# Two moves in GpSimd's instruction order: the halo rows' normalization behind a later power, the keys' low part behind an earlier one

## The chip, the cores and the metric

The kernel runs on the eight cores of one Trainium2 chip. Each core computes 256 of the 2,048 rows of the sequence, with one neighbour row on either side (the halo, two rows), and no core waits for another. The metric is the device time of the slowest core, in microseconds (us).

## The reference, cut to what matters

Four residual layers run one after the other over `x` (2,048 rows of 256):

```python
x = x + L0_xattn(layernorm(x), ctx, lens)      # gathers normed context rows, decayed sums, one projection
x = x + L0_ffn(layernorm(x))                   # 256 -> 1024 -> 256, quantized, with two inner layer norms
x = x + L1_xattn(ctx, layernorm(x), mask)      # 8 heads of 32 over 1,601 keys, masked softmax
x = x + L1_ffn(layernorm(x))                   # 256 -> 1024, 3-tap convolution over rows, silu, 1024 -> 256
```

The second layer ends like this (`act_quant_fake` rounds to 8 bits by the row's largest value):

```python
h = gelu(bitlinear(h, w1, b1))                 # hidden, 1024 wide
h = layernorm(h, ln2_g, ln2_b)                 # (h - mean) * rsqrt(var + eps) * ln2_g + ln2_b
h = bitlinear(h, w2, b2)                       # quantize h, multiply, + b2
```

The third layer's queries are the layer norm of the result. The halo rows are needed because the last layer's convolution reaches one row to either side.

## The kernel before, in words

A core has 258 rows: tile 0 and tile 1 of 128 rows each, and tile 2, the halo, of 2 rows. Every engine runs its own list of instructions, written out by hand, and the lists meet only in semaphores. An engine waits at the head of its list, so whatever is listed behind a waiting instruction waits as well.

The second layer, tile by tile: TensorE multiplies, VectorE adds the bias (`hidden`, L858), ScalarE applies the gelu, the mean and the variance are summed up, and VectorE writes the variance `r2` (L874). GpSimd raises it to the power -0.5 (`rsqrt`, L381, the result is `rc2`). For the tiles 0 and 1 VectorE does the normalization: `gained` (L869) subtracts the mean and multiplies by `ln2_g`, `normed` (L879) multiplies by `rc2` and adds `ln2_b`, both 128x1024. For the halo GpSimd does it, in three passes over 2x1024: L423 (subtract, scale), L425 (times `ln2_g`) and L427 (plus `ln2_b`), each waiting for the one before it through the semaphore `w2h`. Then comes the quantization: the largest value (L886), its scale (L691, L693), ScalarE's rounding (L561), VectorE's `q2` (L901), TensorE's transposes (L1338), ScalarE's copy (L566), and the second product (L1351), which `second` (L907) adds to the rows. `row_norm` (L913 to L917) writes the variance `r3`, GpSimd's power gives `rp3`, and `queries` (L923, L925) the normed queries `zq`.

Queries and keys are split into bf16 parts so that bf16 products give float32 accuracy. For the queries VectorE does it in `query_parts` (L933 to L940): casts, and differences of two tensors. For the keys ScalarE makes the high and the middle part, and GpSimd the low part (L404, 100x1024), which the last two groups of key transposes on TensorE need (L1299). TensorE transposes the query parts (L1358, L1362), and ScalarE (L570) and VectorE (L945) copy them out.

Attention then runs in 17 units: eight heads of tile 0, eight of tile 1, and the halo before the last head of tile 1. In each unit TensorE makes the scores (L1451 and L1453), VectorE adds the mask and finds the extreme (L1108), ScalarE takes the exponentials (L603), TensorE transposes them (L1469), ScalarE copies (L612), and TensorE weighs the values (L1488). What is left of the second layer for tile 1 and for the halo lies between the units in lists of (unit, piece): on VectorE `quantized2(1)` at unit 1, `second(1)` and `row_norm(1)` at 4, `queries(1)` at 5, `query_parts(1)` at 6, `queries_turned(1)` at 8, the halo's largest value at 9, the clip of the third weight (L778) at 10. On TensorE the query parts of tile 1 come at 7.5, and unit 8 is the first of tile 1, whose first product needs ScalarE's copy L570, at unit 7. Where TensorE would wait, `keep_busy` (L1191) runs matmuls that nobody reads.

GpSimd's list around the change: the second weight's scaling (`weight_round(1)`, L399), the low key part, the power of tile 0's hidden norm, the mask in two passes (L408, L410), `X1b` in three (L416), the powers of tile 1's hidden norm, of tile 0's query norm and of the halo's hidden norm, the halo's three passes, the power of tile 1's query norm, and the third weight's scaling (`weight_round(2)`, L399 again, 128x2048).

The order of the powers is fixed by two counting semaphores. VectorE raises `var` with each variance, GpSimd raises `rstd` with each power, and `RSTD2, RSTD3 = (6, 7, 9), (8, 10, 11)` are the counts for hidden norm and query norm of tile 0, tile 1 and the halo.

Of the kernel before, what the change touches and what calls it, by code (L numbers as in the profile page):

```python
# [81 lines left out]
def build(nc, T, out_d):  # L82
    held = ExitStack()
    with held:
        def sb(name, *shape, dt=F32):
            return held.enter_context(nc.sbuf_tensor(name, [P, *shape], dt))
# [114 lines left out]
        nmean, gvar, r2 = (sb(n, NT) for n in ("nmean", "gvar", "r2"))  # L201
# [7 lines left out]
        am2, rc2, sc2, dq2 = (sb(n, NT) for n in ("am2", "rc2", "sc2", "dq2"))  # L209
# [5 lines left out]
        bn3, mv3, r3, rq3 = sb("bn3", NT, 6), sb("mv3", NT, 2), sb("r3", NT), sb("rq3", NT)  # L215
        rp3 = sb("rp3", NT)
# [44 lines left out]
        def semaphores(names):  # L261
            return {n: held.enter_context(nc.semaphore(n)) for n in names.split()}


        ld = semaphores("ld_c1 ld_decays ld_lens ld_x ld_win ld_gres ld_rowx ld_c2 ld_w0 ld_w1 ld_w2 ld_w3 ld_rowf ld_b1 ld_rowh "
                        "ld_k ld_kT ld_v ld_mrow ld_mflag ld_battn ld_conv ld_rest gather0 gather1 gather2 stored")
# [19 lines left out]
        RSTD2, RSTD3 = (6, 7, 9), (8, 10, 11)  # L286
# [9 lines left out]
        def heads(a):  # L296
            return a.rearrange("p t (h d) -> p t h d", d=DH)
# [58 lines left out]
        def _(pool):  # L356
# [21 lines left out]
            def rsqrt(i, out, var):  # L378

                pool.wait_ge(sem["var"], i)  # L380
                g.tensor_tensor(out, var, halfpow[0:out.shape[0], 0:out.shape[1]], ALU.pow).then_inc(sem["rstd"], 1)  # L381
# [15 lines left out]
            def weight_round(i):  # L397
                pool.wait_ge(sem["wrec"], i + 1)
                g.tensor_scalar(Wst[i], Wst[i], wrec[:, i:i + 1], ROUND, ALU.mult, ALU.add).then_inc(sem["wround_last"], 1)  # L399

            pool.wait_ge(sem["w16"], 1)
            weight_round(1)
            pool.wait_ge(sem["Km"], 2)
            g.tensor_tensor(Klow, heads(Krest[0:KW, :, :]), Kmiddle, ALU.subtract).then_inc(sem["Kl"], 1)  # L404
            pool.wait_ge(ld["ld_rowh"], 32)
            rsqrt(RSTD2[0], rc2[:, 0:1], r2[:, 0:1])
            pool.wait_ge(ld["ld_mrow"], 16)
            g.tensor_scalar(masktail[:, :], mtail_i[:, :], -1.0, -MASK_STEP, ALU.add, ALU.mult).then_inc(sem["g_step"], 1)  # L408
            pool.wait_ge(sem["g_step"], 2)
# [7 lines left out]
            rsqrt(RSTD2[1], rc2[:, 1:2], r2[:, 1:2])  # L417
            rsqrt(RSTD3[0], rp3[:, 0:1], r3[:, 0:1])
            rsqrt(RSTD2[HALO], rc2[0:2, HALO:NT], r2[0:2, HALO:NT])
            pool.wait_ge(sem["rstd"], RSTD2[HALO])  # L420
            pool.wait_ge(sem["t2"], 1)
            wh = w2[0:2, HALO % 2, :]
# [2 lines left out]
            g.tensor_tensor(wh, wh, ln2_g[0:2, :], ALU.mult).then_inc(sem["w2h"], 1)  # L425
            pool.wait_ge(sem["w2h"], 2)
            g.tensor_tensor(wh, wh, ln2_b[0:2, :], ALU.add).then_inc(sem["w2h"], 1)  # L427
            rsqrt(RSTD3[1], rp3[:, 1:2], r3[:, 1:2])
            weight_round(2)

            pool.wait_ge(sem["sc2"], NT)
# [30 lines left out]
        def _(act):  # L462
# [127 lines left out]
            def weights(nkt, kw):  # L590
# [22 lines left out]
                if nkt == KT:  # L613
                    for _, piece in between:
                        piece()
                    act.wait_ge(sem["QT_ps"], 1)
                    A.activation(QT[:, :, :], bank(2).rearrange("p (k n) -> p k n", k=DK), ACT.Copy).then_inc(sem["QT"], 1)
                    between = []
# [57 lines left out]
        def _(dve):  # L676
# [401 lines left out]
            def scores(nkt, kw):  # L1078
# [12 lines left out]
                if nkt == KT:  # L1091
                    for _, piece in between:
                        piece()
                    between = []
                    dve.wait_ge(sem["rest_mask"], 1)
# [89 lines left out]
        def _(pe):  # L1185
# [228 lines left out]
            def attend(nkt, kw):  # L1414
# [6 lines left out]
                if nkt == KT:  # L1421
                    for _, piece in between:
                        piece()
                    between = []

                    pe.wait_ge(sem["QA"], TILES)
                    pe.wait_ge(sem["X2"], NT)
                    for t in range(TILES):
                        for k in range(DK):
                            last = TR(bank(2)[:, k * ROWS + t * P:k * ROWS + (t + 1) * P], zq[:, t, k * P:(k + 1) * P], ident)  # L1430
                    last.then_inc(sem["QT_ps"], 1)
                    pe.wait_ge(sem["QT"], 1)
                    pe.wait_ge(sem["rest_mask"], 1)
# [206 lines left out]
```

## Time and profile before

| | before |
|---|---|
| median of 3 runs | 141.39 us (140.82 to 142.30) |
| profiled execution | 141.63 us |
| span of its slowest core (core 3) | 139.1 us |
| spans of the eight cores | 134.1 to 139.1 us |
| busy: PE, PEld, DVE, ACT, POOL | 75%, 52%, 68%, 53%, 29% |

The profiled execution's own time stands beside the span of its slowest core; the span runs from the first to the last instruction on that core, and 2.53 us lie around it. PE is TensorE's matmuls, PEld its weight loads, DVE VectorE, ACT ScalarE, POOL GpSimd. The page of the profile also shows the span in 40 slices of about 3.5 us each, in tenths; PEclk is the clock that TensorE was granted, 9 being 90% of full speed or more:

```
PE   0135717994099388489979999899999858888990
DVE  0758070689979888996817949937685468699940
POOL 6004752302047771109904303003990020000000
PEclk9999975799758968965589999999999999999999
```

In a row of the timeline the first number is the start, in us from the start of the span, the second the duration, then engine, line, operation, what it writes and reads, the shapes, and in brackets how long the engine had been idle and what ended that. Durations of GpSimd instructions contain the time in which they were held up.

### The profile page before, as it was taken

What the parts mean: (1) busy time and instruction counts of PE and PEld (TensorE: products, weight loads), DVE (VectorE), ACT (ScalarE), POOL (GpSimd) and SP (SyncE); (2) the same over time, 40 slices, a digit from 0 to 9 for tenths busy, and PEclk for the clock granted to TensorE, in tenths of its full rate; (3) what the DMA queues carried; (4) which work ended last, traced back from release to release, by engine and by line L of the source; (5) the groups of instructions that cost most, each with busy time, mean ns of one, the idle gap of its engine ahead of it and who ended that gap; (6) DMA issues with size and microseconds to landing.
All of it is one profiled execution on the core that took longest, in us unless ns stands there. A gap on an engine that the chain in (4) does not pass through costs nothing.

```text
span 139.1 us, 2413 instructions; the slowest of 8 cores (134.1 to 139.1 us)
## 1 busy us (share of the span) xinstructions
PE 103.8 (75%) x856; PEld 71.9 (52%) x856; DVE 94.6 (68%) x271; ACT 73.6 (53%) x141; POOL 40.5 (29%) x65
## 2 busy tenths in 40 slices
PE   0135717994099388489979999899999858888990
PEld 0124215543044377375756677566757457766760
DVE  0758070689979888996817949937685468699940
ACT  0000536649969667995473575943545411566460
POOL 6004752302047771109904303003990020000000
PEclk9999975799758968965589999999999999999999
DMA  3658741999999940000000000000000000000002
GB/s 86 132 123 227 164 174 21 268 261 137 182 309 257 226 162 0 0 0 7 0 0 0 0 0 7 0 0 0 5 0 0 0 0 5 2 0 0 0 14 85
DMA packets 7910, 9.93 MB, mean 71 GB/s; under 512 B 1828, under 2 KB 6852, under 8 KB 7892
## 3 DMA queue, kind: packets, MB, share of 16 engines
q1 hardware_dynamic: 5556, 8.14, 24.0%
q10 hardware_dynamic: 2144, 0.98, 3.2%
q0 software_dynamic: 192, 0.59, 1.2%
q8 instruction: 9, 0.15, 0.4%
q14 instruction: 9, 0.07, 0.2%
HBM read 9.44 MB, written 0.26 MB: 70 GB/s over the span
## 4 chain that ended last, share of the span: by engine, by line
PE 35%; DVE 24%; issue 12%; DMA 8%; ACT 8%; POOL 5%; ACTq 4%; POOLq 0%; DVEq 0%
DMA row_d<-in_g_init 8%; PE banks L1191 5%; PE banks L1488 4%; PE banks L1252 3%; PE banks L1469 3%; PE banks L1267 3%; PE banks L1453 2%; POOL row_h L456 2%; PE banks L1451 2%; ACTq L470 2%; POOL rc L381 2%; DVE arena L879 2%; PE banks L1325 2%; ACT arena L549 2%; DVE am L886 2%
## 5 line engine op out<-in xcount | busy, mean ns | idle before, releaser
L1191 PE MATMUL banks<-ones 128*128 128x128 bf16 x248 | 19.4, 237 | 6.1 <-DVE arena L879 2.1
L1191 PEld LDWEIGHTS banks<-ones 128*128 128x128 bf16 x248 | 16.4, 107 | 8.5 <-DVE arena L879 2.3
L1488 PE MATMUL banks<-arena,V 100*32 100x128 f32 x128 | 16.9, 275 | 0.1
L612 ACT ACTIVATE arena<-banks 100x512 f32<-100x512 f32 (+1 forms) x17 | 9.7, 572 | 13.5 <-PE banks L1469 13.4
L1488 PEld LDWEIGHTS banks<-arena,V 100*32 100x32 f32 x128 | 12.7, 109 | 3.1 <-issue 3.0
L381 POOL TENSOR_TENSOR rc<-r,halfpow 128x1 f32<-128x1 f32 (+3 forms) x6 | 5.9, 977 | 27.9 <-DVE r L874 10.7
L603 ACT ACTIVATE arena<-arena,mn 128x400 f32<-128x400 f32 (+1 forms) x17 | 10.6, 624 | 6.1 <-DVE mn L1108 6.1
L1108 DVE CUSTOM_DVE_ANT_0 arena<-banks,masktail 128x400 f32<-128x400 f32 (+1 forms) x17 | 9.6, 565 | 5.7 <-PE banks L1453 5.2
L1469 PE MATMUL banks<-ident,arena 128*100 128x128 f32 (+1 forms) x68 | 11.2, 288 | 0.0
L496 ACT ACT_TABLE_LOAD x1 | 1.3, 1283 | 15.6 <-issue 15.6
L1469 PEld LDWEIGHTS banks<-ident,arena 128*100 128x100 f32 (+1 forms) x68 | 7.0, 134 | 3.6 <-issue 2.0
L399 POOL TENSOR_SCALAR staged<-staged,wrec 128x2048 f32<-128x2048 f32 x3 | 5.9, 1972 | 7.5 <-DVE wrec L769 7.5
L1451 PE MATMUL banks<-KA,QA 128*128 128x400 bf16 x16 | 6.2, 385 | 0.0
L1453 PE MATMUL banks<-KB,QB 64*128 64x400 bf16 x16 | 6.1, 383 | 0.0
L384 POOL DMA_INDIRECT arena<-in_ctx,idx x3 | 3.1, 1028 | 9.7 <-DVE idx L740 9.2
L381 POOL TENSOR_TENSOR rp<-r,halfpow 128x1 f32<-128x1 f32 (+1 forms) x3 | 1.6, 544 | 14.3 <-DVE r L917 14.3
L480 ACT ACTIVATE W<-staged 128x2048 bf16<-128x2048 f32 x3 | 5.7, 1893 | 0.0
L1252 PE MATMUL banks<-arena 128*128 128x256 f32 (+1 forms) x12 | 4.6, 555 | 0.8 <-ACT arena L516 0.8
L858 DVE SCALAR_TENSOR_TENSOR arena<-banks,dq,row_h 128x512 f32<-128x512 f32 (+1 forms) x6 | 4.3, 744 | 1.1 <-PE banks L1325 1.1
L637 ACT ACTIVATE undo<-banks 128x128 f32<-128x128 f32 (+1 forms) x3 | 0.7, 245 | 7.8 <-PE banks L1520 7.8
L907 DVE SCALAR_TENSOR_TENSOR XB<-banks,dq,X1b 128x256 f32<-128x256 f32 (+1 forms) x3 | 1.4, 480 | 4.9 <-PE banks L1351 4.9
L1559 PE MATMUL banks<-arena,row_h 128*128 128x256 f32 x18 | 4.5, 383 | 0.4 <-DVE arena L1125 0.4
(237 smaller groups left out, 251.9 us busy)
## 6 DMA issues: line engine op xcount, KB each, us to landing
staged<-in_w SPq DMA_DIRECT2D x4, 1024.0 KB, 18.7
row_h<-in_b SPq DMA_DIRECT2D x1, 512.0 KB, 13.3
row_h<-in_ln_g SPq DMA_DIRECT2D x1, 512.0 KB, 13.7
row_h<-in_ln_b SPq DMA_DIRECT2D x1, 512.0 KB, 16.2
Krow<-in_k SPq DMA_DIRECT2D x1, 400.0 KB
V<-in_v SPq DMA_DIRECT2D x1, 400.0 KB
KTtail<-in_kT SPq DMA_DIRECT2D x1, 400.0 KB, 22.1
X<-in_x SPq DMA_DIRECT2D x1, 384.0 KB, 5.0
```

The source lines that it names most:

```text
L381: g.tensor_tensor(out, var, halfpow[0:out.shape[0], 0:out.shape[1]], ALU.pow).then_inc(sem["rstd"], 1)
L399: g.tensor_scalar(Wst[i], Wst[i], wrec[:, i:i + 1], ROUND, ALU.mult, ALU.add).then_inc(sem["wround_last"], 1)
L480: A.activation(W16[i][:, :], Wst[i][:, :], ACT.Abs, accum_out=asum[:, i:i + 1]).then_inc(sem["wabs"], 1)
L603: A.activation(Ex[0:n, u % 2, :], Sc[0:n, u % 2, :], ACT.Exp, bias=mn[0:n, u:u + 1], scale=-1.0, accum_out=esum[0:n, u:u + 1]).then_inc(se ...
L612: A.activation(ET[0:kw, i % 2, 0:b - a, 0:n], bank(4 + i % 2)[0:kw, 0:(b - a) * P].rearrange("p (a n) -> p a n", n=P)[:, :, 0:n], ACT.Copy ...
L1108: V_.tensor_tensor_reduce(Sc[0:n, u % 2, a * kw:b * kw], bank(i % 2)[0:n, 0:(b - a) * kw], mask[0:n, a * kw:b * kw], 1.0, 3.0e38, ALU.add, ...
L1191: M(bank(i)[:, 0:P], ones16[:, :], ones16[:, :], start=True, stop=True)
L1252: M(psX[t][0:n, :], zT0[:, k, cols[t]], WinT[:, k, :], start=k == 0, stop=False)
L1451: M(o, QA[:, t, h, :], KA[:, h, :], start=True, stop=False)
L1453: last = M(o, QB[r, t, h // 2, :], KB[r, h // 2, :], start=False, stop=True)
L1469: last = TR(bank(4 + i % 2)[0:kw, (j - a) * P:(j - a) * P + n], Ex[0:n, u % 2, j * kw:(j + 1) * kw], ident[0:n, 0:n])
L1488: last = M(o, v[:, h * DH:(h + 1) * DH], ET[0:kw, i % 2, j - a, :], start=first, stop=final)
```

## The change

The power of tile 0's hidden norm, with the wait for the rows `ln2_g` and `ln2_b`, now stands ahead of the low key part, and the power of tile 1's query norm ahead of the halo's three passes. No instruction is added or taken away, and no wait.

```diff
             weight_round(1)
+            pool.wait_ge(ld["ld_rowh"], 32)
+            rsqrt(RSTD2[0], rc2[:, 0:1], r2[:, 0:1])
             pool.wait_ge(sem["Km"], 2)
             g.tensor_tensor(Klow, heads(Krest[0:KW, :, :]), Kmiddle, ALU.subtract).then_inc(sem["Kl"], 1)
-            pool.wait_ge(ld["ld_rowh"], 32)
-            rsqrt(RSTD2[0], rc2[:, 0:1], r2[:, 0:1])
             pool.wait_ge(ld["ld_mrow"], 16)
...
             rsqrt(RSTD2[HALO], rc2[0:2, HALO:NT], r2[0:2, HALO:NT])
+            rsqrt(RSTD3[1], rp3[:, 1:2], r3[:, 1:2])
             pool.wait_ge(sem["rstd"], RSTD2[HALO])
             pool.wait_ge(sem["t2"], 1)
...
             g.tensor_tensor(wh, wh, ln2_b[0:2, :], ALU.add).then_inc(sem["w2h"], 1)
-            rsqrt(RSTD3[1], rp3[:, 1:2], r3[:, 1:2])
             weight_round(2)
```

## Rows read from the trace of the kernel before

**Rows 1.** Spans and mean granted clock of two cores.
```profile
core 0: 137.4 us, clock 0.949
...
core 3: 139.1 us, clock 0.900
```

**Rows 2.** The chain of waits of core 3: start, us, what.
```profile
46.84 1.50 DVE arena L879
```

**Rows 3.** Timeline of core 3, GpSimd, 42 to 49 us.
```profile
42.09 2.13 POOL L404 TENSOR_TENSOR arena<-arena 100x1024 bf16<-100x1024 f32 x1
45.78 0.86 POOL L381 TENSOR_TENSOR rc<-r,halfpow 128x1 f32<-128x1 f32 x1 [1.55 <-DVE r L874]
46.73 0.52 POOL L408 TENSOR_SCALAR masktail<-mtail_i 128x400 f32<-128x400 int32 x1
47.36 1.43 POOL L410 TENSOR_SCALAR masktail<-masktail,nbattn 128x400 f32<-128x400 f32 x1
```

**Rows 4.** Timeline of core 3, VectorE, both instructions of L879.
```profile
46.84 1.48 DVE L879 SCALAR_TENSOR_TENSOR arena<-arena,rc,row_h 128x1024 f32<-128x1024 f32 x1
...
57.16 1.26 DVE L879 SCALAR_TENSOR_TENSOR arena<-arena,rc,row_h 128x1024 f32<-128x1024 f32 x1
```

**Rows 5.** Waits of core 3: us in total, times, longest us.
```profile
POOL rc L381 <- DVE r L874: 10.7, 3, 5.2
```

**Rows 6.** Timeline of core 3, GpSimd, 63 to 78 us.
```profile
63.39 1.18 POOL L423 TENSOR_SCALAR arena<-arena,nmean,rc 2x1024 f32<-2x1024 f32 x1
64.65 2.34 POOL L425 TENSOR_TENSOR arena<-arena,row_h 2x1024 f32<-2x1024 f32 x1
67.07 2.68 POOL L427 TENSOR_TENSOR arena<-arena,row_h 2x1024 f32<-2x1024 f32 x1
75.05 0.55 POOL L381 TENSOR_TENSOR rp<-r,halfpow 128x1 f32<-128x1 f32 x1 [5.30 <-DVE r L917]
75.59 1.97 POOL L399 TENSOR_SCALAR staged<-staged,wrec 128x2048 f32<-128x2048 f32 x1
```

**Rows 7.** Timeline of core 3, VectorE, L901 and L925 of both tiles.
```profile
51.27 0.69 DVE L901 TENSOR_SCALAR q<-arena 128x1024 bf16<-128x1024 f32 x1 [0.56 <-ACT arena L561]
...
58.65 0.41 DVE L925 TENSOR_SCALAR arena<-XB,mv,rq 128x256 f32<-128x256 f32 x1
...
64.78 2.77 DVE L901 TENSOR_SCALAR q<-arena 128x1024 bf16<-128x1024 f32 x1
...
75.82 1.88 DVE L925 TENSOR_SCALAR arena<-XB,mv,rq 128x256 f32<-128x256 f32 x1
```

**Rows 8.** Timeline of core 0, VectorE and GpSimd, the second tile's L901.
```profile
65.97 1.07 DVE L901 TENSOR_SCALAR q<-arena 128x1024 bf16<-128x1024 f32 x1
...
66.56 2.68 POOL L425 TENSOR_TENSOR arena<-arena,row_h 2x1024 f32<-2x1024 f32 x1
```

**Rows 9.** Timeline of core 3, VectorE, 78 to 80.4 us, the second tile's query parts.
```profile
78.11 0.42 DVE L933 CAST QPa<-arena 128x512 bf16<-128x512 f32 x1
78.56 0.43 DVE L935 TENSOR_TENSOR qrest<-arena,QPa 128x256 f32<-128x256 f32 x1
79.02 0.43 DVE L937 CAST QPa<-qrest 128x512 bf16<-128x512 f32 x1
...
79.56 0.42 DVE L940 TENSOR_TENSOR QPb<-qrest,QPa 128x256 bf16<-128x256 f32 x1
79.90 0.57 DVE L1108 CUSTOM_DVE_ANT_0 arena<-banks,masktail 128x400 f32<-128x400 f32 x1
```

**Rows 10.** Timeline of core 3, ScalarE and TensorE, from the query copy on.
```profile
81.61 1.01 ACT L570 ACTIVATE QA<-banks 128x1024 bf16<-128x1024 bf16 x1
...
82.98 0.33 PE L1451 MATMUL banks<-KA,QA 128*128 128x400 bf16 x1
```

**Rows 11.** Core 3 around 66 us: a window (the ninth column, 0.50, is PEclk); L1451.
```profile
66.00:68.00 2.00, 2.00 (x13) 1.41 (x13) 2.00 (x4) 0.00 (x0) 1.92 (x2) 0.50 0.00 0
...
65.77 0.54 PE L1451 MATMUL banks<-KA,QA 128*128 128x400 bf16 x1
```

## The prediction before the run

> **What bounds the kernel now.** I read the cores' spans first: the slowest core, core 3, takes 139.1 us, while core 0 takes 137.4 [rows 1]. The profiled execution took 141.63 us, so 2.53 lie around its span; it is 0.24 above the median of 141.39, and I add to 141.63. The page's second part then shows TensorE busy in nearly all slices of the second half, and the chain of waits runs there from one unit of attention to the next on TensorE. Before that, the chain runs through VectorE: the first tile's hidden norm (L879) at 46.84 is a link of it [rows 2]. So VectorE's delays count directly until about 60 us, and from 73 us only where they make TensorE wait. GpSimd is 29% busy; what it costs the others is the question here.
>
> **How GpSimd and VectorE hold each other.** L408 started at 46.73, 0.11 ahead of L879, and L879 took 1.48 where the same form took 1.26 later: held 0.22, to 47.06, which is 0.19 before L408's recorded end. L410, of L408's size, took 1.43 against 0.52, and ended with L879 [rows 3, 4]. So a VectorE instruction with two inputs in SBUF and a GpSimd pass exclude each other, and the first to start goes through. The same holds for VectorE's one-input passes: L901 took 2.77 beside L425, against 0.69 alone, and L925 1.88 beside L399, against 0.41 [rows 6, 7]. On core 0 L901 had only L423's tail to wait for (1.07), went in between two passes, and L425 behind it took 2.68 against 2.34 [rows 6, 8]. A hold thus lasts until about 0.19 before the holder's recorded end, and then the one that asked first follows.
>
> **Part one: the low key part behind the first power.** Nothing is removed. The power at 45.78 waited 1.55 us for VectorE with the low part already done [rows 3], so it is not earlier. It ends at 46.64, and in L408's place, at 46.73, the low part L404 now starts: 2.13 us, to 48.86, letting go at 48.67. L879 asks at 46.84, as now, and ends at 48.67 + 1.26 = 49.93 instead of 46.84 + 1.48 = 48.32: +1.6 on the chain. Behind L404 the two mask passes and the three X1b passes come 2 us later, and now lie beside the weight clip and the first quantization, both one-input passes: I add 0.3, half of one L408, bounds 0 and 0.5. They still finish before the second power, since GpSimd's 10.7 us of waiting before three such powers [rows 5] leave about 3.9 for the second, once 1.55 and the longest, 5.2, are taken off. The keys' last transposes on TensorE (L1299) now wait for 48.86; L879's end is later than that, and the filler matmuls behind them fill time that TensorE spent waiting anyway. Part one: +1.9; from -0.2 (L404 doesn't hold L879, and L408's 0.22 goes) to +2.4.
>
> **Part two, what it frees.** The three passes no longer run beside L901, which took 2.77 on core 3: 2.08 of VectorE come free there, on three more cores as well. Core 0 had no such stall, and its span is only 1.7 shorter [rows 1, 8]; so the slowest core can gain at most 1.7, as core 0 is next. In core 3 TensorE ran at a granted clock of 0.50 (the 1.2 GHz level) without a gap there [rows 11], so much of L901's delay was covered. I take -0.8, bounds 0 and -1.7. The second query norm itself does not move: GpSimd had been idle 5.30 us before that power, waiting for VectorE [rows 6].
>
> **Part two, what it adds.** Behind that power (75.05 + 0.55 = 75.60) follow L423, L425, L427 and only then L399. On core 3's clock times, without part one's shift:
> L423 runs 75.65 to 76.83 and holds L925 until 76.64; L925 ends at 77.05, 0.65 earlier than now.
> L425 runs 77.0 to 79.34. VectorE's unit-5 score, which reads PSUM, goes beside it; then the cast L933 asks at about 77.5, is held to 79.15 and ends at 79.57.
> L427 has asked since 79.42 and runs to 81.85, so L935, with two SBUF inputs, is held to 81.66 and ends at 82.09.
> L399 asks at 81.9, behind L935 but ahead of L937, and runs to 84.0; the cast L937 is held to 83.8.
> From L937's start to L940's end it takes 0.96 [rows 9], so L940 ends at 84.76 instead of 79.98: +4.8.
> Behind L940 on VectorE stands unit 6's score (L1108), which now starts 0.08 before L940's end. ScalarE needs it for unit 6's exponentials, which stand ahead of the copy L570 of the second tile's queries, and TensorE's first product of tile two, L1451 at 82.98, needs that copy, 0.36 after its end [rows 10]. Filler matmuls cover that 0.36, and behind the copy they are over, so no cover is left: the 4.8 go through to TensorE, which has no later slack to give them back. GpSimd's round of the third weight ends at 84.0, before unit 6's score starts, and the clip that waits for it stands units behind; the halo's maximum, too, finds its rows done at 81.85. So nothing else is late. No DMA is moved.
> No row shows a cast beside a GpSimd pass. Its lower bound is no hold: L933 ends at 77.9, L935 is held to 79.15, L937 is done at 80.05, and L940, held by L427 to 81.6, ends at 82.0: +2.0. I take 4.8, because the casts' 0.43 for 512 elements beside L901's 0.69 for 1,024 [rows 7, 9] is the pace of the one-input passes that are held.
> The Trainium skill bears on this unseen step. Its page "SBUF — State Buffer", section "Who interferes with whom", says that copy, cast and tensor_scalar can all enter the two-port modes and so contend with GpSimd; by it the casts are held and the sum stays at 4.8, without it it would be 2.0.
>
> **TensorE's clock.** TensorE now stands still for some 4 us after 81 us. At the clock of 0.50 L1451 took 0.54, at full clock 0.33 [rows 10, 11]. If the clock falls after the gap, a unit's two products lose 0.4, and its transposes and weighing perhaps as much again. I take +0.5 for part of a unit, bounds 0 and 2.2 (nearly three units).
>
> **Sum.** 141.63 + 1.9 + 4.8 - 0.8 + 0.5 = 148.0 us.
>
> **Rivals.**
> Casts not held: 141.63 + 1.9 + 2.0 - 0.8 + 0.5 = 145.2. For it: no row shows one held; against: their pace.
> Clock: the stall throws TensorE back to 0.50 for several units and the freed L901 gives nothing on the slowest core: 141.63 + 2.4 + 4.8 + 2.2 = 151.0. For it: core 3's long low stretch; against: TensorE has been at full clock since 73 us, and filler stands ahead of L1451.
> Only part one counts: passes and query parts interleave so that unit 6's score is not late. 141.63 + 1.9 - 0.8 = 142.7. Against it: L399 alone already held L925 for 1.47.
> VectorE first: L879 starts before L404, which then waits; part one becomes -0.2 and the sum 148.0 - 1.9 - 0.2 = 145.9. It decides within 0.11 us, and L408 was first. The Trainium skill, in the same section of "SBUF — State Buffer", says that the order of issue and not the shape of the operation decides who waits; the trace agrees (1.43 for L410, 1.48 for L879).
> Faster: the freed L901 is the whole effect. L404 yields to L879 (-0.2), the query parts stay inside 0.36 at L1451, and the slowest core gains the full 1.7: 141.63 - 1.7 - 0.2 = 139.7. It decides at L940's end: above 80.3 the gain is eaten from there.
>
> **How the numbers follow.** Forecast 0.63 (its own range 146.3 to 149.8), casts not held 0.12, clock 0.11, only part one 0.07, VectorE first 0.04, faster 0.03. The likeliest is 148.0 us. 144.6 to 150.6 leaves out part one alone, the faster case and half of the clock case, 0.16. A measurement of this kernel tells about 1% from no change, 1.4 us: 142.7 lies just at that, so faster 0.03, within 1% 0.05, slower 0.92.
>
> **What would show it.** In the profile after: L404 starting behind the power and L879 at about 3.1 us; L901 of the second tile at 0.69; L423, L425 and L427 behind the power of L381 with L925 at about 1.2; L933 and L935 at about 2 and 2.5; L937 at about 2.1; L570 4 to 5 us later after L907 than now. The prediction is wrong if L879 stays under 1.6, if the casts stay at 0.43, or if TensorE's first product of tile two comes no later after L907 than it does now.

## The result and the profile after

The changed kernel took 153.11 us, the median of four runs (152.31 to 156.33), beside 141.10 for the kernel before on the same chip: a ratio of 1.0885 with a 95% interval of 1.0725 to 1.1045. It is slower by 12 us, 2.5 us beyond the upper end of the predicted range. The profiled execution took 152.81 us; the span of its slowest core, now core 5, is 149.8 where core 3 had 139.1 [rows 1]. The times of kernels here are medians of all runs, while a ratio with an interval leaves out runs in a slower state, in which the cores of one die, or the whole run, lag behind.

The first view is the page's: the span's line and the 40 slices of about 3.7 us.

```profile
span 149.8 us, 2413 instructions; the slowest of 8 cores (142.6 to 149.8 us)
PE   0138379950971986688991999999999995789890
DVE  0766624799798897982899456322569377598951
POOL 6005913020509902010498011000496001000000
PEclk9999955998576599999997555555999999999998
```

There is a run of fives in PEclk, in the slices 23 to 28 (82 to 105 us), where the kernel before has nines; TensorE is busy all through it. To price the parts I cut each core's span at four instructions that start on VectorE: L879 of the first tile, and L907 of the first tile, the second and the halo. Each column below is the difference of two starts in the timeline; "to L879" counts from the start of the span, "rest" to its end.

| | to L879 | to tile 0's L907 | to tile 1's | to the halo's | rest | span |
|---|---|---|---|---|---|---|
| before, core 3 | 46.84 | 8.73 | 18.05 | 19.81 | 45.67 | 139.1 |
| before, core 0 | 49.41 | 8.22 | 14.43 | 19.80 | 45.54 | 137.4 |
| after, core 5 | 45.98 | 11.00 | 14.58 | 32.17 | 46.07 | 149.8 |
| after, all | 44.83-51.09 | 10.24-11.51 | 14.46-14.67 | 24.86-32.17 | 45.63-46.45 | 142.6-149.8 |

From core 3 before to core 5 after: -0.86 + 2.27 - 3.47 + 12.36 + 0.40 = 10.7. The fourth column is the one to explain.

GpSimd on core 5 after, in its timeline (the rows that answer to [rows 3, 6]; the halo's passes are L424, L426 and L428 here, the low part L406):

```profile
44.92 0.85 POOL L381 TENSOR_TENSOR rc<-r,halfpow 128x1 f32<-128x1 f32 x1 [3.75 <-DVE r L874]
45.75 2.12 POOL L406 TENSOR_TENSOR arena<-arena 100x1024 bf16<-100x1024 f32 x1
...
72.99 0.55 POOL L381 TENSOR_TENSOR rp<-r,halfpow 128x1 f32<-128x1 f32 x1 [8.30 <-DVE r L917]
73.54 1.18 POOL L424 TENSOR_SCALAR arena<-arena,nmean,rc 2x1024 f32<-2x1024 f32 x1
74.81 2.34 POOL L426 TENSOR_TENSOR arena<-arena,row_h 2x1024 f32<-2x1024 f32 x1
77.22 2.41 POOL L428 TENSOR_TENSOR arena<-arena,row_h 2x1024 f32<-2x1024 f32 x1
79.63 2.13 POOL L399 TENSOR_SCALAR staged<-staged,wrec 128x2048 f32<-128x2048 f32 x1
```

And VectorE there (answering to [rows 4, 7, 9]):

```profile
45.98 2.97 DVE L879 SCALAR_TENSOR_TENSOR arena<-arena,rc,row_h 128x1024 f32<-128x1024 f32 x1
51.90 1.22 DVE L901 TENSOR_SCALAR q<-arena 128x1024 bf16<-128x1024 f32 x1 [0.60 <-ACT arena L561]
...
65.46 0.69 DVE L901 TENSOR_SCALAR q<-arena 128x1024 bf16<-128x1024 f32 x1
...
73.77 1.10 DVE L925 TENSOR_SCALAR arena<-XB,mv,rq 128x256 f32<-128x256 f32 x1
...
75.28 2.15 DVE L933 CAST QPa<-arena 128x512 bf16<-128x512 f32 x1
77.47 2.45 DVE L935 TENSOR_TENSOR qrest<-arena,QPa 128x256 f32<-128x256 f32 x1
79.96 2.08 DVE L937 CAST QPa<-qrest 128x512 bf16<-128x512 f32 x1
...
82.16 0.41 DVE L940 TENSOR_TENSOR QPb<-qrest,QPa 128x256 bf16<-128x256 f32 x1
```

Read the two lists side by side, by end times. L406 ends at 47.87, and L879, which asked in between, at 48.95, 1.08 later. L426 ends at 77.15 and the cast L933 at 77.43; L428 at 79.63 and L935 at 79.92; L399 at 81.76 and L937 at 82.04. Each instruction of VectorE ends a little after the pass that held it, and instructions and passes alternate. The holds are the same on all eight cores within 0.03 us. L901 of the second tile, held for 2.08 in [rows 7], is bare, which means that nothing held it.

From L907 of the second tile to L940's end it takes 11.01 us, before 6.36: 4.65 more. The next lines show what that does to TensorE on core 5. Before, on core 3, the products L1451 started 2.11 us apart at this place (82.98, 85.09, 87.20), and L1488 took 1.06. The first two lines are core 3 before, the others core 5 after:

```profile
85.09 0.34 PE L1451 MATMUL banks<-KA,QA 128*128 128x400 bf16 x1
...
87.20 0.34 PE L1451 MATMUL banks<-KA,QA 128*128 128x400 bf16 x1
...
82.10 1.03 PE L1358 MATMUL banks<-ident,QPa 128*128 128x128 bf16 x8 [3.22 <-DVE QPa L937]
...
86.16 0.54 PE L1451 MATMUL banks<-KA,QA 128*128 128x400 bf16 x1
...
89.95 0.52 PE L1451 MATMUL banks<-KA,QA 128*128 128x400 bf16 x1
...
91.86 1.92 PE L1488 MATMUL banks<-arena,V 100*32 100x128 f32 x8
93.71 0.52 PE L1451 MATMUL banks<-KA,QA 128*128 128x400 bf16 x1
```

TensorE stood still for 3.22 us ahead of the query parts (L1358), waiting for the cast L937, and afterwards a unit takes 3.76 (93.71 - 89.95) instead of 2.11. The windows of cores 5 and 6 say why (start, end and length in us; busy time of PE, PEld, DVE, ACT, POOL; the number behind these is the granted clock):

```profile
80.00:82.00 2.00, 0.00 (x0) 0.00 (x0) 2.00 (x2) 0.00 (x0) 1.75 (x1) 0.62 0.00 0
82.00:84.00 2.00, 1.90 (x15) 1.64 (x16) 1.96 (x8) 0.91 (x3) 0.00 (x0) 0.50 0.00 0
84.00:86.00 2.00, 2.00 (x14) 1.47 (x13) 0.02 (x1) 1.82 (x4) 0.00 (x0) 0.50 0.00 0
...
92.00:94.00 2.00, 2.00 (x9) 1.21 (x8) 1.47 (x2) 2.00 (x4) 0.00 (x0) 0.50 0.00 0
...
102.00:104.00 2.00, 2.00 (x10) 1.14 (x9) 0.27 (x1) 0.00 (x0) 0.00 (x0) 0.50 0.00 0
104.00:106.00 2.00, 2.00 (x14) 1.17 (x13) 1.77 (x9) 0.53 (x2) 0.54 (x1) 0.90 0.00 0
...
84.00:86.00 2.00, 2.00 (x14) 1.47 (x13) 0.03 (x1) 1.83 (x4) 0.00 (x0) 0.50 0.00 0
86.00:88.00 2.00, 2.00 (x12) 1.05 (x11) 0.70 (x3) 0.09 (x1) 0.00 (x0) 0.64 0.03 8
88.00:90.00 2.00, 2.00 (x15) 1.26 (x14) 1.85 (x5) 1.12 (x3) 0.53 (x1) 1.00 0.01 4
```

The first six are core 5, the last three core 6. The clock falls to 0.50, the 1.2 GHz level, in the gap. On core 6 it is back at about 87 us; on core 5 only at about 104, though TensorE was busy for at least 1.66 us of every window of 2 us from 82 to 104. Core 6's stretch to the halo's L907 is 25.42, core 5's 32.17.

### The profile page after: what moved, and what is told of

Same layout as the page of the kernel before. It is cut to its first block, busy times and chain, and to the rows that moved or that the text cites. A ratio compares the mean times of both kernels' runs of the same rounds, so it can differ in the third digit from the quotient of the medians.

```text
span 149.8 us, 2413 instructions; the slowest of 8 cores (142.6 to 149.8 us)
## 1 busy us (share of the span) xinstructions
PE 111.1 (74%) x856; PEld 74.8 (50%) x856; DVE 99.2 (66%) x271; ACT 73.9 (49%) x141; POOL 40.3 (27%) x65
## 4 chain that ended last, share of the span: by engine, by line
PE 34%; DVE 27%; issue 18%; POOL 10%; ACT 6%; DMA 2%; POOLq 0%; DVEq 0%; ACTq 0%
PE banks L1488 6%; PE banks L1191 4%; PE banks L1252 4%; POOL rc L381 3%; PE banks L1469 3%; PE banks L1267 3%; PE banks L1325 2%; POOL row_h L456 2%; DVE qrest L935 2%; POOL arena L384 2%; DMA lens_i<-in_lens 2%; DVE QPa L933 2%; DVE QPa L937 2%; POOL arena L406 1%; DVE arena L761 1%
## 5 line engine op out<-in xcount | busy, mean ns | idle before, releaser
L1488 PE MATMUL banks<-arena,V 100*32 100x128 f32 x128 | 21.2, 321 | 0.1
L1191 PE MATMUL banks<-ones 128*128 128x128 bf16 x248 | 18.7, 235 | 3.4 <-POOL rc L381 1.5
L1488 PEld LDWEIGHTS banks<-arena,V 100*32 100x32 f32 x128 | 14.9, 128 | 5.0 <-issue 3.8
L1469 PE MATMUL banks<-ident,arena 128*100 128x128 f32 (+1 forms) x68 | 12.4, 312 | 0.0
L1469 PEld LDWEIGHTS banks<-ident,arena 128*100 128x100 f32 (+1 forms) x68 | 7.7, 143 | 4.1 <-issue 2.7
L399 POOL TENSOR_SCALAR staged<-staged,wrec 128x2048 f32<-128x2048 f32 x3 | 6.1, 2024 | 7.8 <-DVE wrec L769 7.8
L1451 PE MATMUL banks<-KA,QA 128*128 128x400 bf16 x16 | 6.3, 393 | 0.7 <-ACT QA L570 0.7
L907 DVE SCALAR_TENSOR_TENSOR XB<-banks,dq,X1b 128x256 f32<-128x256 f32 (+1 forms) x3 | 1.4, 480 | 7.2 <-PE banks L1351 7.2
L1252 PE MATMUL banks<-arena 128*128 128x256 f32 (+1 forms) x12 | 5.4, 628 | 0.8 <-ACT arena L516 0.8
L1325 PE MATMUL banks<-W,q1T 128*128 128x512 bf16 (+1 forms) x12 | 4.8, 570 | 0.2 <-issue 0.2
L1351 PE MATMUL banks<-W,q2T 128*128 128x256 bf16 (+1 forms) x24 | 4.0, 321 | 1.3 <-ACT q2T L566 1.3
```

Source lines behind the costliest of these rows:

```text
L1191: M(bank(i)[:, 0:P], ones16[:, :], ones16[:, :], start=True, stop=True)
L1252: M(psX[t][0:n, :], zT0[:, k, cols[t]], WinT[:, k, :], start=k == 0, stop=False)
L1325: last = M(bank(UP_BANKS[t][a])[0:n, :], q1T[:, k, cols[t]], w0aT[:, k, a * 512:(a + 1) * 512], start=k == 0, stop=k == DK - 1)
L1451: M(o, QA[:, t, h, :], KA[:, h, :], start=True, stop=False)
L1469: last = TR(bank(4 + i % 2)[0:kw, (j - a) * P:(j - a) * P + n], Ex[0:n, u % 2, j * kw:(j + 1) * kw], ident[0:n, 0:n])
L1488: last = M(o, v[:, h * DH:(h + 1) * DH], ET[0:kw, i % 2, j - a, :], start=first, stop=final)
```

## The experiments

Each experiment ran beside the kernel before on the same chip. That kernel's median was 141.97 (139.38 to 142.74) beside the first four below, 140.90 (139.73 to 142.56) beside the next four and 141.18 (139.50 to 144.27) beside the last. None leaves out any part of the reference.

**Part one alone.** The diff's first half: the power ahead of the low key part, the halo's passes as before.

```diff
+            rsqrt(RSTD2[0], rc2[:, 0:1], r2[:, 0:1])
             pool.wait_ge(sem["Km"], 2)
             g.tensor_tensor(Klow, ...)
-            rsqrt(RSTD2[0], rc2[:, 0:1], r2[:, 0:1])
```

> Only the low key part is moved behind the first power; the halo's passes stay where they were. Theory (the low part holds L879 on VectorE, the rest of the 12 us is part two with the clock): L879 of the first tile takes 2.9 to 3.0 us instead of 1.48, the time is 1.5 to 3 us above before, 142.6 to 144.1. Rival (part one is hidden, all 12 us are part two): L879 may be long but the time stays within 1 us of before, 140.1 to 142.1.

Measured: 142.81 us (142.24 to 143.32), 0.84 above before's median. That kernel's runs spread from 139.38 to 142.74 here, so the price of part one alone is not settled; the stretches say more. L879 took 2.97 on every core, and the stretch to tile 0's L907 10.24 to 11.17 where it had been 8.21 to 8.74. But the next stretch was 14.50 to 14.60 on all cores, where before four of them had 16.94 to 18.05: from 60 to 72 us the granted clock was 1.00 on all eight, before 0.57 to 0.92 on five. So the hold costs what was forecast, and in the profiled executions the slowest core gets it back in the next stretch, where the clock stays up. Why the clock holds there was not tried.

Part one also opens a gap on TensorE, which now waits for the low key part. The first line is core 3 before, the others core 5 of the changed kernel:

```profile
48.38 1.07 PE L1191 MATMUL banks<-ones 128*128 128x128 bf16 x16 [2.10 <-DVE arena L879]
...
48.01 1.54 PE L1299 MATMUL banks<-ident,arena 100*64 100x100 bf16 x32 [3.89 <-POOL arena L406]
49.49 4.77 PE L1191 MATMUL banks<-ones 128*128 128x128 bf16 x51
...
56.98 0.48 DVE L907 SCALAR_TENSOR_TENSOR XB<-banks,dq,X1b 128x256 f32<-128x256 f32 x1 [0.70 <-PE banks L1351]
```

This gap is 3.13 to 4.22 us in part one alone, where TensorE waited at most 2.10 around L879 before. From 48 to 52 us the clock of core 5 is 0.50, and the 51 fillers last until after 54, past the end of L901 at 53.12; VectorE's L907 then waits 0.70 for the second product.

**Part two alone.** The diff's second half.

```diff
             rsqrt(RSTD2[HALO], rc2[0:2, HALO:NT], r2[0:2, HALO:NT])
+            rsqrt(RSTD3[1], rp3[:, 1:2], r3[:, 1:2])
...
-            rsqrt(RSTD3[1], rp3[:, 1:2], r3[:, 1:2])
             weight_round(2)
```

> Only the halo's three passes are moved behind the second tile's query norm. Theory (holds on L933, L935, L937 of 2.1 to 2.5 us each, a TensorE gap of about 3.2 us ahead of L1358, then a low clock of TensorE whose length differs by core): 147 to 151 us, TensorE's granted clock near 0.50 after the gap on most cores, and the second tile's L901 at 0.69. Rival (the clock stretch comes from part one's longer gap early on, part two costs only its holds): 144.5 to 146.5 us with the clock at 1.00 after the gap.

Measured: 149.08 us (147.37 to 150.61). L879 is at 1.48, and the second tile's holds are those of the whole change to 0.02 us. The stretch to the halo's L907 is 24.67 to 26.62 on seven cores and 31.26 on core 6. Part two carries most of the loss: 149.08 - 141.97 = 7.1 of it. The two halves alone make 0.84 + 7.1 = 7.9, and the whole change costs 12. A likely reason, which no run tested: part one's gain on the slowest core can't be had twice. Core 6 here already takes only 14.47 from tile 0's L907 to tile 1's, so part one's 2 us would add to it in full. And two of the four runs lie at 147.4 and 147.6, two at 150.6, so the median falls between them.

**The change with the gap filled.** The only edit puts 56 filler matmuls on TensorE, ahead of the second tile's query parts.

```diff
-   (7.5, lambda: query_parts(1)),
+   (7.5, lambda: keep_busy(56, 6)), (7.5, lambda: query_parts(1)),
```

> The changed kernel with 56 filler matmuls on TensorE ahead of the second tile's query parts, in the time in which it otherwise stands still. All holds on VectorE stay as in the changed kernel. Theory (TensorE's low clock after the gap is the part of the 12 us that the holds don't explain): clock near 1.00 after 82 us on all cores, the time falls by 3 to 6 us against the changed kernel, to 147 to 150. Rival (the holds and waits alone cost 12 us, the clock is a by-product): 152 to 154, or more by the fillers.

Measured: 145.80 us (145.42 to 146.49), below the 147 to 150 that I had expected: the clock was worth more. The holds are unchanged (2.15 to 2.17, 2.45, 2.08 to 2.10), but the stretch to the halo's L907 is 24.22 to 24.26 on all eight cores. Core 5 in the gap, by windows and timeline:

```profile
80.00:82.00 2.00, 2.00 (x37) 1.89 (x34) 1.98 (x1) 0.00 (x0) 1.83 (x1) 1.00 0.03 8
82.00:84.00 2.00, 1.89 (x22) 1.47 (x20) 1.97 (x8) 0.83 (x3) 0.00 (x0) 1.00 0.00 0
...
78.77 3.29 PE L1191 MATMUL banks<-ones 128*128 128x128 bf16 x56
82.17 0.62 PE L1358 MATMUL banks<-ident,QPa 128*128 128x128 bf16 x8
```

The query parts start no earlier (82.17 against 82.10), but at 1.00. This separates the two costs of part two: the holds alone are 24.25 - 19.80 = 4.45 us, and the clock that falls in the gap is 153.11 - 145.80 = 7.3 us on the slowest core. The two kernels were not measured side by side; by their distances from the kernel before (12.0 and 3.8) the difference is 8.2. Either way the clock cost more than all the holds.

**The halo's passes moved elsewhere.** The order of before, with two waits on GpSimd: the passes start behind the second tile's L901, and the third weight's scaling behind its query parts, so that they hold neither L901 nor L925.

```diff
-            pool.wait_ge(sem["t2"], 1)
+            pool.wait_ge(sem["q2"], 2)
             wh = w2[0:2, HALO % 2, :]
...
+            pool.wait_ge(sem["Ql"], 2)
             weight_round(2)
```

> The kernel before, with two waits of GpSimd made later: the halo's three passes wait for the second tile's L901 to be done, and the third weight's scaling waits for the second tile's query parts to be done. Theory (only the overlap with VectorE's passes in SBUF costs): L901 of the second tile takes 0.69 on all cores, L925 0.41, nothing else is late, and the time is 0.5 to 2.5 us below before, 138.6 to 140.6. Rival (L901's hold was covered by TensorE, and delays of GpSimd's list cost as much): within 0.5 us of before, 140.6 to 141.6, or above.

Measured: 141.61 us (139.62 to 143.07), no gain. L901 is at 0.69 and L925 at 0.41 or 0.42 on every core, yet core 2 still takes 18.04 from tile 0's L907 to tile 1's. Its VectorE (lines one higher) and a window:

```profile
63.41 0.69 DVE L902 TENSOR_SCALAR q<-arena 128x1024 bf16<-128x1024 f32 x1
...
62.00:64.00 2.00, 2.00 (x9) 0.73 (x9) 1.09 (x3) 0.90 (x2) 0.00 (x0) 0.50 0.03 8
```

My theory missed here: the 18.05 of core 3 before came with TensorE at 0.50, and not from L901's 2.77.

The hold did have a price where TensorE was back at full clock, though not on the slowest core. Core 1 of the kernel before:

```profile
63.34 2.80 DVE L901 TENSOR_SCALAR q<-arena 128x1024 bf16<-128x1024 f32 x1
...
66.20 0.62 PE L1338 MATMUL banks<-ident,q 128*128 128x128 bf16 x8 [0.98 <-DVE q L901]
```

Cores 1 and 5 took 16.94 in this stretch before. With L901 bare and nearly the same clocks, the same two cores take 15.27 and 15.14 here: the hold cost them 1.7 to 1.8.

**The change with one wait more.** The third weight's scaling waits for the second tile's query parts, so that it no longer holds L937.

```diff
+            pool.wait_ge(sem["Ql"], 2)
             weight_round(2)
```

> The changed kernel, but the third weight's scaling on GpSimd waits until the second tile's query parts are done, so that it holds none of them. Theory (each pass holds what it meets for its own length): the second cast, held 2.08 us in the changed kernel, takes 0.43, the casts and difference before it stay at 2.16 and 2.45; TensorE's gap ahead of L1358 shrinks from 3.2 to about 1.5 us; from the second tile's L907 to the halo's it takes 22.6 us plus what the clock adds, and the time is 145 to 150 us. Rival (the last hold is made up by the order of the list): less than 0.5 us from the changed kernel's 24.3 to 32.2 in that stretch.

Measured: 144.60 us (144.51 to 145.68), 1.028 of before [1.020, 1.036], a little under the expected range. L937 is bare and TensorE's gap is half as long (core 0, lines one higher):

```profile
79.38 2.45 DVE L936 TENSOR_TENSOR qrest<-arena,QPa 128x256 f32<-128x256 f32 x1
81.87 0.43 DVE L938 CAST QPa<-qrest 128x512 bf16<-128x512 f32 x1
...
82.35 1.00 PE L1359 MATMUL banks<-ident,QPa 128*128 128x128 bf16 x8 [1.57 <-DVE QPa L938]
```

The stretch to the halo's L907 is 22.57 to 23.10 on all cores; on core 0 the clock was 0.61 and 0.54 in the windows from 82 to 86, and 1.00 from there. Core 7, at 22.57, stayed at 1.00. One hold of 1.65 less (2.08 - 0.43) takes 8.5 us off the changed kernel: 1.65 as a hold and the rest through the clock.

**Passes and scaling both behind the query parts.** The order of the change's second half, with nothing of it beside the parts.

```diff
+            rsqrt(RSTD3[1], rp3[:, 1:2], r3[:, 1:2])
             pool.wait_ge(sem["rstd"], RSTD2[HALO])
-            pool.wait_ge(sem["t2"], 1)
+            pool.wait_ge(sem["Ql"], 2)
...
-            rsqrt(RSTD3[1], rp3[:, 1:2], r3[:, 1:2])
             weight_round(2)
```

> The kernel before, with the halo's passes and the third weight's scaling both waiting until the second tile's query parts are done (low key part as before). Theory (only the overlap costs): L901 0.69, L925 0.41, casts 0.43; the halo's largest value and the clip of the third weight come up to 1 us late; from the second tile's L907 to the halo's 19.8 to 20.8 us, the time 140 to 143 us. Rival (passes so late delay the halo by their whole length of 6 us): 24 us or more in that stretch, 145 us or more.

Measured: 143.18 us (140.33 to 147.33), a ratio of 1.0016 [0.9949, 1.0083], the same as before. The second tile's L901, L925 and query parts are all bare. The stretch to the halo's L907 is 20.72 to 20.74 on five cores and 21.95 to 23.20 on three: 0.9 or more above 19.80, with the halo's rows now late. TensorE waits 1.58 or 1.59 us for the halo's L901 on every core, and on the three cores the clock then falls to 0.50 or 0.51 in at least one window.

**The gap without the holds.** The kernel just shown, and TensorE waits for the halo's third pass ahead of the second tile's query parts.

```diff
-   (7.5, lambda: query_parts(1)),
+   (7.5, lambda: pe.wait_ge(sem["w2h"], 3)), (7.5, lambda: query_parts(1)),
```

> As the kernel with passes and scaling behind the query parts, but TensorE also waits for the halo's third pass ahead of the second tile's query parts: a gap of about 3.9 us without any hold on VectorE's query parts. Theory (the gap itself drops the clock): the parts stay at 0.42 to 0.43, the clock is near 0.50 after the gap on most cores, and the stretch from the second tile's L907 to the halo's is longer by 3.5 us plus 0.6 to 8 us, differing by core; time 145 to 152. Rival (the clock falls because of what the holds do): longer by 3.5 to 4 us on all cores alike, clock 1.00, time 144 to 146.

Measured: 148.56 us (146.50 to 149.21). On core 4:

```profile
71.36 0.42 DVE L933 CAST QPa<-arena 128x512 bf16<-128x512 f32 x1
71.82 0.42 DVE L935 TENSOR_TENSOR qrest<-arena,QPa 128x256 f32<-128x256 f32 x1
72.28 0.43 DVE L937 CAST QPa<-qrest 128x512 bf16<-128x512 f32 x1
...
79.50 1.03 PE L1358 MATMUL banks<-ident,QPa 128*128 128x128 bf16 x8 [3.98 <-POOL arena L428]
```

No hold is left on these instructions, the parts are done by 73.3, and the gap of 3.98 alone lowers the clock (L1358 at 1.03 instead of 0.62, and windows at 0.50 or 0.51 on all eight cores). The stretch is 25.53 to 26.25, on core 4 26.19 - 20.72 = 5.5 more than without the wait, the wait itself included. No core stayed low for 20 us here.

**TensorE kept busy ahead of all this.** The kernel with the passes moved elsewhere, and 102 more filler matmuls in TensorE's gaps before the first unit.

```diff
-            keep_busy(14, 5)
+            keep_busy(44, 5)
...
-            keep_busy(9, 6)
+            keep_busy(19, 6)
```

The seven other calls between these grow as well: 16 to 24, 12 to 18, 11 to 20, 8 to 12, 9 to 23, 9 to 21, 13 to 22.

> The kernel with both of GpSimd's waits made later (the one where L901 and L925 run bare), with 94 more filler matmuls on TensorE in its gaps from the first tile's hidden norm to the first score. Theory (what sets the slowest core in that stretch is TensorE's clock, not L901's hold): granted clock near 1.00 from 48 to 73 us on all cores, 14.4 to 14.7 us from the first tile's L907 to the second's on all cores where 14.5 to 18.0 were, and a time of 137.5 to 140. Rival (the fillers cost what they save, or the clock falls all the same): 141 to 143.

Measured: 138.01 us (136.86 to 138.21), 0.979 of before [0.971, 0.987]. All eight cores take 8.21 to 8.23, 14.44 to 14.48 and 19.80 to 19.81 in the three stretches. The sum of the added fillers is 102; the 94 of the expectation was a miscount.

**The same fillers on the kernel before.** GpSimd's list is untouched here.

> The kernel before, GpSimd's list untouched, with the 102 extra filler matmuls of the run between-filled in TensorE's early gaps (its expectation says 94, a miscount) and nothing else. It asks what L901's hold is worth by itself. Theory (the clock sets the slowest core, and L901's 2.77 is itself a result of a late start at the low clock): at full clock all cores run as core 0 did, L901 comes between two passes at about 1.07 and L925 stays at 1.88; from the first tile's L907 to the second's 14.4 to 14.6 on all cores, from there to the halo's 19.80, and the time 137.5 to 139.0, the same as with the passes moved. Rival (the prediction's step of -0.8: the hold costs the slowest core): L901 is at 2.77 on some cores, the stretch there 15.1 or more, and the time 139.0 to 140.5, 0.8 to 2.1 above the run with the passes moved.

Measured: 137.48 us (137.26 to 139.60), 0.980 of before [0.973, 0.986]: as fast as with the passes moved. Core 0's VectorE:

```profile
63.91 1.07 DVE L901 TENSOR_SCALAR q<-arena 128x1024 bf16<-128x1024 f32 x1
...
72.21 1.88 DVE L925 TENSOR_SCALAR arena<-XB,mv,rq 128x256 f32<-128x256 f32 x1
```

All cores now run as core 0 ran before [rows 8]: L901 at 1.03 to 1.07, the three stretches 8.21 to 8.23, 14.43 to 14.48 and 19.80 to 19.81. L901's 2.77 was a consequence of the low clock, which shifted it against GpSimd's passes, and L925's 1.88 costs nothing: the last stretch is 19.80 or 19.81 with it and, in the run before, without it. This kernel and the last one beat both the kernel before and the changed one.

## Why the prediction was off

The direction and the holds came as forecast. The step that failed is the price of TensorE's clock, set at 0.5 us and at most 2.2, where the runs showed 7.3 to 7.9. The gain from L901, -0.8, failed as well: it did not reach the slowest core.

- **Part one, +1.9.** Where it grew least, the stretch grew by 2.02 (10.24 against 8.22): 1.49 of L879 (2.97 against 1.48), and 0.53 from the first tile's L901 (1.22 against 0.69), for which the text had 0.3. It was on the chain, as said; L406 was first on every core, so the rival "VectorE first" falls. The text let fillers fill time that TensorE spent waiting anyway; on core 5 the gap of 3.89 lowered the clock and they ran over, which makes its stretch 0.76 longer than 10.24. That the total, 2.27 against core 3, comes near 1.9 is in part luck, as core 3 before had lost 0.51 (8.73 against 8.22) itself. Alone part one cost 0.84 by the medians, as the next stretch ran at full clock on all cores. That gain was in no step.
- **What part two frees, -0.8.** Wrong. L901 came bare, but the runs with bare L901 (passes moved) and with L901 at 1.07 (fillers on before) show that its hold was worth nothing to the slowest core; cores 1 and 5, which lost 1.7 to 1.8 by it, were not the slowest. The text took the 1.7 between the spans of core 3 and core 0 as the bound of what L901 gives back, and 0.8 of it as the gain. That 1.7 was something else: core 3 lost 3.62 and 0.51 in the two stretches at the low clock, and core 0 had reached L879 2.57 later. The 3.47 that core 5 gained in this stretch over core 3 came with part one: with part two alone, and L901 bare, core 4 still took 18.06.
- **What part two adds, +4.8.** Right in each hold: L925 1.10 (1.2 was forecast), L933 2.15 and L935 2.45 (2 and 2.5), L937 2.08 (2.1), L940's end 4.65 later after L907 (4.8). TensorE's gap came ahead of the query parts, not ahead of L1451, and was 3.22 where the text had some 4. With the gap filled it costs 4.45 at the halo's L907. The unseen step, the casts, is settled: they are held like the other one-input passes, and the rivals "casts not held" and "only part one" fall. The Trainium skill's page "SBUF — State Buffer", section "Who interferes with whom", says that a cast can enter a two-port mode and so contend with GpSimd. The trace agrees, with 2.15 and 2.08 against 0.42 and 0.43 bare.
- **TensorE's clock, +0.5 with bounds 0 and 2.2.** This is the step that failed. By core, the stretch to the halo's L907 above 24.25 gives 0.6, 2.4, 1.7, 7.0, 1.2, 7.9, 1.2 and 2.4. The metric takes the slowest core, so the term was 7.9 in the profiled execution and 7.3 by the medians of the changed kernel and of the one with the gap filled. Both factors were too small: the text had a unit lose 0.8 at the low clock, where it lost 1.65 (3.76 against 2.11), and it had part of a unit, nearly three at most, where core 5 stayed low for some 22 us. The upper bound of "nearly three units" rested on no row, and there were rows for a better one: core 3 before spent 18.05 where core 0 spent 14.43, so a low stretch had already cost 3.6. I had seen that stretch [rows 11] and used its L1451, not its length. Even 3.6 is less than half of what came.

Core 5 by steps: 2.27 for part one, -3.47 for the next stretch, 4.45 of holds, 7.91 of clock, and -0.46 at the two ends make the 10.7. The rival "clock" (151.0, a chance of 0.11) named what decided, a TensorE thrown back to 0.50 for several units with nothing gained from L901; its price of 2.2 was too small as well.

## What to carry to other kernels

A hold of VectorE by GpSimd can be worked out to tenths of a microsecond from the rows; but when the sum of holds makes TensorE stand still, the clock has to be priced on the core where it goes worst. The longest low stretch that the trace shows anywhere is a start, not a bound (3.6 us there, 7.9 here). Spans that differ by core in the same code are to be read window by window for the clock before a stalled instruction is blamed: the stall may follow from the clock. Fillers that nobody reads, put into the gap, gave back 7.3 us here; so did a shorter gap, 8.5 with one hold less. In the early gaps of the kernel before, fillers gave 2% (ratio 0.980), where moving its passes gave nothing.

## What the runs showed of the hardware

Cores 5 and 6 ran the same instructions at the same times, within 0.02 us, from the gap of 3.22 us until 87.1 us; then core 6's clock rose, and core 5's stayed at 0.50 for 17 us more, while TensorE was busy for 2.00 of 2.00 us in all windows from 86 to 104 but one (1.66 from 96 to 98). The other cores, with gaps of 3.21 to 3.23, show other lengths (core 0 about 3.4 us, cores 1, 2, 4 and 7 about 6 to 8, core 3 about 20). The Trainium skill's page "TensorE: Matmul & The Clock Gate", Part 1, says that "the default state is throttled, and activity releases the throttle". Core 6 agrees; on core 5 the clock came back only after 17 us more of the same work. What sets the length stays open. With the gap filled no core fell here. With the longer gap of 3.98 none stayed low for so long, and with gaps of 1.56 or 1.57 seven cores fell and core 7 did not: the length of the gap alone doesn't decide.

A pass of GpSimd over two partitions (L426, 2x1024, 2.34 us) held an instruction of VectorE over 128 just as the low part's 100 did: what a pass cost the other engine here was its duration, not how much of the memory it touched.
